# Second scores in half steps, two pair sums in four joined on GpSimd, and another spread of the first pass over the second

## The chip, the cores and the metric

The kernel runs on all 8 cores of one Trainium2 chip, each with one batch of two and one quarter of its 1024 tokens (256 tokens). The metric is the device time of the slowest core, in microseconds (us), as the median of several runs. The cores don't talk to each other.

## The reference, cut to what matters

A token block with two cross attentions and two feed-forward parts. The change lies in the second attention (16 heads of 32, over 2048 context rows, with a mask):

```python
q = _split_heads(query @ Wq + bq)
k = _split_heads(key @ Wk + bk)
v = _split_heads(value @ Wv + bv)
logits = jnp.einsum('bhqd,bhkd->bhqk', q, k) * scale
logits = logits + mask.astype(logits.dtype) * NEG
attn = jax.nn.softmax(logits, axis=-1)
out = jnp.einsum('bhqk,bhkd->bhqd', attn, v)
```

All is in float32.

## The kernel before, in words

Three stages follow each other: `first_stage` (first attention, the small feed-forward, keys and values of the second attention), `second_stage` (the softmax and the values of the second attention) and `third_stage` (the projection and the large feed-forward). The change lies in `second_stage`, which runs from about 200 to 309 us.

Its 16 heads are worked on as four **quads** of four heads. Each quad needs two passes over the 2048 keys:

- The **first pass** finds each row's maximum. A tile is one head, 128 tokens and 512 keys: one matmul into one PSUM bank (L1102, by `score_tile`), then a reduction of VectorE into `part_max` (L1238). A quad has 32 tiles. The tiles of quads 1 to 3 are spread over the periods of the quads before (`first_pass_order`, with counts in `QUAD1_SLOTS` and `LATER_SLOTS`; a triple is the number of tiles at a period's three places). Three banks (`FIRST`) are used in turn; tile i waits for the reduction of tile i-3. After the last tile, `shift_of` makes the shift of the exponent on VectorE: a reduction, a `tensor_scalar` (L1185), a copy (L1187) and a `scalar_tensor_tensor` (L1188). TensorE turns it (`turn`, L1267) and VectorE writes it into the queries (L1193), for which the next quad's first second-score matmul waits.
- The **second pass** has 16 steps to a quad. Step g: four matmuls of 256 columns, one for each head (L1296), into two banks; one exponent of ScalarE over both banks, 128x1024 (L1159), into one of four `probs` buffers; 16 records of values matmuls on columns of 32 (L1308). Two such pairs of banks alternate (`SECOND`), so a step waits for the exponent of the step before the last.
- The sum over the keys: GpSimd adds the probs of steps 2j and 2j+1 (`pair_sum`, L1137), and TensorE sums the result over partitions with ones (L1315, 8 records), into the same bank as the values. In the last quad VectorE adds instead (L1199, L1203), and joins pairs by twos.

A **period** p is two steps. TensorE's order in it is written out by hand in `tensor`: `second(2p)`, first tiles of place 0, `second(2p+1)`, tiles of place 1, `visit(p-1)` (the values of steps 2p-2 and 2p-1 and the sum of pair p-1), tiles of place 2. Quad u has the periods 8u to 8u+7; there are 32 periods. The instructions of every engine run in the order written, and all waits are semaphores: ScalarE's exponent of step g waits until pair (g-4)//2 is added and its values are done, since it overwrites these probs; GpSimd's pair j waits until the buffer of pair j-2 has been used. In periods 9, 17 and 25 VectorE also computes four reciprocals for the quad before (L1213), one behind each tile; GpSimd multiplies by them (L1143).

Of the kernel before, what the change touches and what calls it, by code (L numbers as in the profile page):

```python
# [11 lines left out]
ALU = mybir.AluOpType  # L12
# [13 lines left out]
KT = SK // P  # L26
# [258 lines left out]
def first_stage(nc, d, s, sh, m, sem):  # L285
# [528 lines left out]
    def tensor(pe):  # L814
# [65 lines left out]
        for step in ORDER:  # L880
# [104 lines left out]
            elif kind == "query1":  # L985
# [23 lines left out]
def first_pass_order():  # L1009

    beside = [[[], [], []] for _ in range(PERIODS)]
    before = []
    for u in range(1, QUADS):
        start = (u - 1) * QP
        tiles = [("tile", u, h, t, n) for h in range(HPQ) for t in range(QT) for n in range(NCH)]
        slots = QUAD1_SLOTS if u == 1 else LATER_SLOTS
        places = [(start + p, place) for p, counts in slots.items() for place, n in enumerate(counts) for _ in range(n)]
        if u == 1:  # L1020
            before, tiles = tiles[:LED], tiles[LED:]
        assert len(places) >= len(tiles)
# [3 lines left out]
    return before, beside  # L1026


def second_stage(nc, d, s, sh, m, sem):
# [22 lines left out]
    SHIFT_STEPS = 4  # L1052

    def pair_ready(j):

        return (pair_added, j + 1) if j < POOL_PAIRS else (pair_by_dve, j - POOL_PAIRS + 1)

    def pair_used(j):


        if j < POOL_PAIRS:
            return sums_done, j + 1
        i, second_of_two = divmod(j - POOL_PAIRS, 2)
        return (sums_done, POOL_PAIRS + i + 1) if second_of_two else (group_added, i + 1)

    def load_head(sp, head):

        quad, rows, slot = head // HPQ, slice(head % HPQ * HD, (head % HPQ + 1) * HD), head % HEAD_SLOTS
        if head >= HEAD_SLOTS:
            sp.wait_ge(second_done, KT * ((head - HEAD_SLOTS) // HPQ + 1))  # L1070
# [60 lines left out]
    def gpsimd(pool):  # L1131
        for j in range(POOL_PAIRS + SCALE_AT + 1):
            if j < POOL_PAIRS:
                pool.wait_ge(exp_done, 2 * j + 2)
                if j >= 2:
                    pool.wait_ge(*pair_used(j - 2))
                nc.gpsimd.tensor_tensor(pair_sum[j % 2][:, :, :], probs[2 * j % P_SLOTS][:, :, :],  # L1137
                                        probs[(2 * j + 1) % P_SLOTS][:, :, :], ALU.add).then_inc(pair_added, 1)
            if j % QP == SCALE_AT and j >= QP:
                u = j // QP - 1  # L1140
                pool.wait_ge(inverted, CHUNKS * (u + 1))
                pool.wait_ge(both_moved, u + 1)
                nc.gpsimd.tensor_tensor(o_all[:, u, :], both[:, 0:OWN], inverse[:, :], ALU.mult).then_inc(o_scaled, 1)  # L1143

    def scalar(act):
        def move_both(u):
            act.wait_ge(values_done, (u + 1) * KT)
            act.wait_ge(sums_done, (u + 1) * QP)
            if u > 0:
# [3 lines left out]
        for g in range(STEPS):  # L1153
            act.wait_ge(second_done, g + 1)
# [15 lines left out]
    def vector(dve):  # L1170
# [24 lines left out]
        def add_pairs(j):  # L1195

            dve.wait_ge(exp_done, 2 * j + 2)
            dve.wait_ge(*pair_used(j - 2))
# [16 lines left out]
        def divide_last():  # L1215

            u = QUADS - 1
            dve.wait_ge(sums_done, POOL_PAIRS + len(LAST_SUMS))
            dve.wait_ge(o_scaled, u)
# [41 lines left out]
    def tensor(pe):  # L1261
# [24 lines left out]
        def second(g):  # L1286
            u, kt = divmod(g, KT)
            if kt == 0 and u > 0:
                pe.wait_ge(first_read, first_at[("turn", u)] + 1)
            if g >= 2:  # L1290
                pe.wait_ge(exp_done, g - 1)
            else:
                pe.wait_ge(shift_moved, 1)
                pe.wait_ge(sh.act_done, ACT_AT[("v", NCH - 1, CT - 1)])
            for h in range(HPQ):
                last = mm(ps[:, SECOND[g % 2] + h // 2, h % 2 * OWN:(h % 2 + 1) * OWN],  # L1296
                          k_aug[(u * HPQ + h) % HEAD_SLOTS][:, cols(kt)], q_aug[u][:, h, :], start=True, stop=True)
            last.then_inc(second_done, 1)

        def values(g):  # L1300
            u, kt = divmod(g, KT)
            if kt == 0:
                pe.wait_ge(sh.act_done, ACT_AT[("v", NCH - 1, CT - 1)])
                if u > 0:
                    pe.wait_ge(both_moved, u)
            pe.wait_ge(exp_done, g + 1)
            for h in range(HPQ):
# [22 lines left out]
        def visit(p):  # L1330
# [3 lines left out]
            if p < POOL_PAIRS:  # L1334
                sum_pair(p)
            elif p > POOL_PAIRS + 1 and p % 2 == 0:
                sum_last((p - POOL_PAIRS) // 2 - 1)

        def last_visit():
# [4 lines left out]
            add_up(probs[(STEPS - 2) % P_SLOTS], LAST_SUM, 0, False, False)  # L1344
            pe.wait_ge(exp_done, STEPS)
            add_up(probs[(STEPS - 1) % P_SLOTS], LAST_SUM, 0, False, True).then_inc(sums_done, 1)
# [24 lines left out]
def third_stage(nc, d, out, sh, m, sem):  # L1371
# [92 lines left out]
    def tensor(pe):  # L1464
# [12 lines left out]
        def turn(t):  # L1477
            pe.wait_ge(ln_done, t + 1)
            if t == 0:
                pe.wait_ge(sh.exp_done, STEPS)  # L1480
            else:
# [140 lines left out]
```

## Time and profile before

| what | value |
|---|---|
| median of 3 runs | 341.91 us (341.56 to 342.31) |
| the profiled execution | 342.0 us |
| its span, slowest core (core 1) | 340.2 us |
| spans of the other cores | 338.8 to 339.8 us |
| granted TensorE clock | 1.00 on all cores |
| PE busy in the span | 325.6 us (96%) |
| DVE, ACT, POOL busy | 221.3, 149.1, 115.2 us |

PE is TensorE, DVE is VectorE, ACT is ScalarE, POOL is GpSimd. A row of the timeline gives start, duration (both us), engine, line and operation, what it writes and reads, and how many equal instructions it stands for; brackets give the idle time before it and what ended that. A merged row's duration runs from the first start to the last end. Matmuls overlap each other, so what one costs is the distance from its start to the start of what follows. The profiled execution is 0.09 us above the median.

### The profile page before, as it was taken

To read this page: it belongs to the slowest core of one execution; us is meant where nothing else is said; L and a number is where in the kernel's file an instruction comes from. 1 tells how busy PE (TensorE), PEld (TensorE's weight loads), DVE (VectorE), ACT (ScalarE), POOL (GpSimd) and SP (SyncE) were. 2 spreads that over 40 slices of the span, in tenths; PEclk is the share of its full clock that TensorE was granted. 3 is DMA by queue.
4 is the path that set the end of the run, shared out by engine and by line. 5 is a ranking of instruction groups with operands and counts; after the bars stand their busy time and mean duration, and the time that the engine had idled before them with its cause. 6 is when DMAs were issued, how large, how long until landed. Compare 5 with 4: busy or idle time off the path is not lost.

```text
span 340.2 us, 6286 instructions; the slowest of 8 cores (338.8 to 340.2 us)
## 1 busy us (share of the span) xinstructions
PE 325.6 (96%) x2373; PEld 256.0 (75%) x2373; DVE 221.3 (65%) x380; ACT 149.1 (44%) x234; POOL 115.2 (34%) x97
## 2 busy tenths in 40 slices
PE   1999999999999999999999999999999999999896
PEld 1798989898899987777888766667667666664795
DVE  5483855588737862644558898888877983885411
ACT  1373514304926451141311134566556555982463
POOL 5020301000760266560300007667657658200400
PEclk9999999999999999999999999999999999999999
DMA  6999999495999299850836119109505960000001
GB/s 171 312 313 297 107 218 346 106 212 143 122 251 220 101 189 215 201 106 0 176 94 144 54 52 191 31 18 228 131 0 142 308 204 0 2 2 0 4 15 49
DMA packets 24046, 46.56 MB, mean 137 GB/s; under 512 B 4778, under 2 KB 7850, under 8 KB 22332
## 3 DMA queue, kind: packets, MB, share of 16 engines
q1 hardware_dynamic: 23724, 46.14, 57.0%
q8 instruction: 20, 0.33, 0.4%
q14 instruction: 10, 0.08, 0.1%
q10 hardware_dynamic: 292, 0.01, 0.1%
HBM read 34.03 MB, written 8.93 MB: 126 GB/s over the span
## 4 chain that ended last, share of the span: by engine, by line
PE 88%; DVE 5%; POOL 2%; issue 1%; DMA 1%; ACT 1%; SPq 0%; DVEq 0%; POOLq 0%
PE ps L165 21%; PE ps L917 12%; PE ps L1102 9%; PE ps L1308 8%; PE ps L1296 8%; PE ps L877 7%; PE ps L951 7%; PE ps L1315 3%; DVE part_max L1238 3%; PE ps L894 3%; PE ps L1509 2%; PE ps L1503 2%; PE ps L1473 2%; PE ps L849 1%; DMA xs<-in_x 1%
## 5 line engine op out<-in xcount | busy, mean ns | idle before, releaser
L1159 ACT ACTIVATE exps<-ps 128x1024 f32<-128x1024 f32 x64 | 62.5, 1024 | 40.4 <-PE ps L1296 40.4
L1137 POOL TENSOR_TENSOR pair_sum<-exps,exps 128x1024 f32<-128x1024 f32 x24 | 57.3, 2386 | 65.3 <-ACT exps L1159 65.3
L1238 DVE TENSOR_REDUCE part_max<-ps 128x1 f32<-128x512 f32 x96 | 61.2, 680 | 12.6 <-PE ps L1102 12.2
L1102 PE MATMUL ps<-k_aug,q_aug 114*128 114x512 f32 x128 | 48.2, 430 | 1.8 <-DVE part_max L1238 0.9
L917 PE MATMUL ps<-w_kv,ctxT 128*128 128x512 f32 x192 | 48.5, 396 | 0.0
L165 PE MATMUL ps<-ctxT,w_kv 128*128 128x512 f32 x192 | 45.0, 391 | 0.0
L917 PEld LDWEIGHTS ps<-w_kv,ctxT 128*128 128x128 f32 x192 | 35.8, 188 | 8.5 <-issue 0.5
L1296 PEld LDWEIGHTS ps<-q_aug,k_aug 114*128 114x128 f32 x256 | 36.9, 188 | 6.8 <-issue 2.5
L165 PEld LDWEIGHTS ps<-ctxT,w_kv 128*128 128x128 f32 x192 | 35.6, 188 | 7.3
L1296 PE MATMUL ps<-q_aug,k_aug 114*128 114x256 f32 x256 | 40.2, 286 | 0.0
L1102 PEld LDWEIGHTS ps<-k_aug,q_aug 114*128 114x128 f32 x128 | 23.0, 188 | 16.0 <-DVE part_max L1238 12.2
L1308 PE MATMUL ps<-exps,v_sb 128*32 128x256 f32 x512 | 34.4, 385 | 0.0
L588 ACT ACTIVATE v_sb<-ps 128x512 f32<-128x512 f32 x16 | 9.5, 596 | 48.1 <-PE ps L917 48.1
L585 ACT ACTIVATE k_part<-ps,bk 128x512 fp32r<-128x512 f32 x16 | 10.9, 686 | 31.5 <-PE ps L165 28.7
L165 PEld LDWEIGHTS ps<-folded,ctxT 128*128 128x128 f32 x192 | 23.4, 189 | 0.2
L165 PE MATMUL ps<-folded,ctxT 128*128 128x258 f32 x192 | 23.5, 282 | 0.0
L785 DVE TENSOR_REDUCE early_max<-ps 128x1 f32<-128x1024 f32 x16 | 19.5, 1224 | 5.2 <-PE ps L1102 5.2
L1308 PEld LDWEIGHTS ps<-exps,v_sb 128*32 128x32 f32 x512 | 13.5, 109 | 12.4 <-issue 4.9
L737 DVE SCALAR_TENSOR_TENSOR k_part<-ps,bk,k_part 128x512 fp32r<-128x512 f32 x16 | 11.8, 739 | 16.9 <-ACT k_part L585 15.6
L951 PE MATMUL ps<-exps_high,ctx_high 128*128 128x258 f32 x64 | 18.3, 285 | 0.0
L951 PE MATMUL ps<-exps_high,ctx_low 128*128 128x258 f32 x64 | 18.1, 282 | 0.0
L951 PE MATMUL ps<-exps_low,ctx_high 128*128 128x258 f32 x64 | 18.0, 282 | 0.0
(199 smaller groups left out, 488.7 us busy)
## 6 DMA issues: line engine op xcount, KB each, us to landing
k_aug<-scratch_k SPq DMA_DIRECT2D x48, 256.0 KB
scratch_k<-k_part SPq DMA_DIRECT2D x32, 256.0 KB, 8.9
stage<-in_ctxT SPq DMA_DIRECT2D x4, 1024.0 KB, 16.9
stage<-in_ctx SPq DMA_DIRECT2D x4, 1024.0 KB, 9.3
q_aug<-q_part SPq DMA_DIRECT2D x48, 32.0 KB, 1.9
k_aug<-rows SPq DMA_DIRECT2D x10, 128.0 KB
w_q_v<-in_wq0T SPq DMA_DIRECT2D x4, 256.0 KB, 7.1
w_k<-in_wk SPq DMA_DIRECT2D x1, 1024.0 KB, 10.8
```

What stands on the lines that cost most here:

```text
L165: last = nc.tensor.matmul(out, w, x, start=(k == 0), stop=(k == len(pairs) - 1))
L737: v.scalar_tensor_tensor(out=k_part[1][slot % K_SLOTS][:, :], in0=ps[:, bank(step), :], scalar=bk1[:, step[2]:step[2] + 1], in1=k_part[0][ ...
L785: v.tensor_reduce(m.early_max[:, i // 2, i % 2:i % 2 + 1], ps[:, at:at + 2, :].rearrange("p n k -> p (n k)"), AX_X, ALU.max).then_inc(dve_ ...
L877: last = mm(out, w, x, start=(k == 0), stop=(k == len(pairs) - 1))
L917: last = mm(out, w, x, start=(j == 0), stop=(j == len(pairs) - 1))
L951: last = mm(ps[:, c, 0:NT], rows[a][:, k, cols(c)], exps[b][:, k, :], start=(n + k + i == 0), stop=(n == NCH - 1 and k == CT - 1 and i == ...
L1102: return nc.tensor.matmul(out, q_aug[u][:, h, cols(t)], k_aug[(u * HPQ + h) % HEAD_SLOTS][:, n * 512:(n + 1) * 512], start=True, stop=True)
L1137: nc.gpsimd.tensor_tensor(pair_sum[j % 2][:, :, :], probs[2 * j % P_SLOTS][:, :, :], probs[(2 * j + 1) % P_SLOTS][:, :, :], ALU.add).then_ ...
L1159: nc.scalar.activation(probs[g % P_SLOTS][:, :, :].rearrange("p (a b) q -> p a (b q)", a=2), ps[:, at:at + 2, :], ACT.Exp).then_inc(exp_do ...
L1238: v.tensor_reduce(part_max[:, h * QT + t, n:n + 1], ps[:, bank, :], AX_X, ALU.max).then_inc(first_read, 1)
L1296: last = mm(ps[:, SECOND[g % 2] + h // 2, h % 2 * OWN:(h % 2 + 1) * OWN], k_aug[(u * HPQ + h) % HEAD_SLOTS][:, cols(kt)], q_aug[u][:, h, : ...
L1308: last = mm(ps[h * HD:(h + 1) * HD, BOTH, 0:OWN], v_sb[kt // CT][:, kt % CT, (u * HPQ + h) * HD:(u * HPQ + h + 1) * HD], probs[g % P_SLOTS ...
```

## The change

1. `SECOND` becomes a ring of three single banks (2, 3, 5). A step is two halves of two heads each; every half has its own wait for the exponent that last used its bank, its own increment, and its own exponent of 128x512. In the last quad the halves go round six banks (2, 3, 5, 0, 1, 6).
2. `FIRST` has four banks (0, 1, 4, 6), and four tiles instead of three are led ahead of period 0.
3. In quads 0 to 2, GpSimd joins pairs 0 and 1 and pairs 4 and 5 of every quad with one more add of the same shape; TensorE sums a joined couple once, one visit later. A quad then has six sums, not eight.
4. `LATER_SLOTS` spreads the tiles otherwise, and the turn of the shift goes from place 0 of the quad's last period to place 1, behind the second step's scores.

```diff
-LED = 3
+POOL_GROUPS = (0, 4)
+LED = 4
-LATER_SLOTS = {-2: (0, 1, 1), -1: (1, 1, 1), 0: (1, 1, 1), 1: (1, 2, 1), 2: (2, 2, 1), 3: (2, 2, 1), 4: (2, 2, 1),
+LATER_SLOTS = {-2: (1, 1, 1), -1: (1, 1, 1), 0: (1, 2, 1), 1: (1, 1, 1), 2: (1, 2, 1), 3: (2, 2, 1), 4: (2, 2, 1),
                5: (2, 2, 1)}
...
-        beside[start + TURN_PERIOD][0].insert(0, ("turn", u))
+        beside[start + TURN_PERIOD][1].insert(0, ("turn", u))
...
+def group_of(j):
+    return next((j % QP - at + 1 for at in POOL_GROUPS if 0 <= j % QP - at < 2), 0)
+def sums_in_visit(p):
+    due = [p - 1] if p > 0 and group_of(p - 1) == 2 else []
+    return due + ([p] if group_of(p) == 0 else [])
...
-    FIRST, SECOND, BOTH, LAST_SUM = (0, 1, 4), (2, 5), 7, 4
+    FIRST, SECOND, BOTH, LAST_SUM = (0, 1, 4, 6), (2, 3, 5), 7, 4
+    LAST_RING, LAST_FROM = (2, 3, 5, 0, 1, 6), 2 * (STEPS - KT)
...
+                if group_of(j) == 2:
+                    pool.wait_ge(pair_added, j + 1)
+                    nc.gpsimd.tensor_tensor(pair_sum[j % 2][:, :, :], pair_sum[(j - 1) % 2][:, :, :],
+                                            pair_sum[j % 2][:, :, :], ALU.add).then_inc(pool_group_added, 1)
...
-            at = SECOND[g % 2]
-            nc.scalar.activation(probs[g % P_SLOTS][:, :, :].rearrange("p (a b) q -> p a (b q)", a=2),
-                                 ps[:, at:at + 2, :], ACT.Exp).then_inc(exp_done, 1)
+            for half in range(2):
+                act.wait_ge(second_done, 2 * g + half + 1)
+                nc.scalar.activation(probs[g % P_SLOTS][:, 2 * half:2 * half + 2, :].rearrange("p b q -> p (b q)"),
+                                     ps[:, half_bank(2 * g + half), :], ACT.Exp).then_inc(exp_done, 1)
...
-            for h in range(HPQ):
-                last = mm(ps[:, SECOND[g % 2] + h // 2, h % 2 * OWN:(h % 2 + 1) * OWN],
-                          k_aug[(u * HPQ + h) % HEAD_SLOTS][:, cols(kt)], q_aug[u][:, h, :], start=True, stop=True)
-            last.then_inc(second_done, 1)
+            for half in range(2):
+                used = half_bank_used(2 * g + half)
+                if used is not None:
+                    pe.wait_ge(exp_done, used + 1)
+                for h in (2 * half, 2 * half + 1):
+                    last = mm(ps[:, half_bank(2 * g + half), h % 2 * OWN:(h % 2 + 1) * OWN],
+                              k_aug[(u * HPQ + h) % HEAD_SLOTS][:, cols(kt)], q_aug[u][:, h, :], start=True, stop=True)
+                last.then_inc(second_done, 1)
...
         def sum_pair(j):
-            pe.wait_ge(*pair_ready(j))
+            if group_of(j) == 2:
+                pe.wait_ge(pool_group_added, groups_before(j) + 1)
+            else:
+                pe.wait_ge(*pair_ready(j))
...
             if p < POOL_PAIRS:
-                sum_pair(p)
+                for j in sums_in_visit(p):
+                    sum_pair(j)
```

The other lines of the diff only rescale semaphore counts.

## Rows read from the trace of the kernel before

**Rows 1.** The page, part 1: busy time, share, instructions of TensorE.
```profile
PE 325.6 (96%) x2373; PEld 256.0 (75%) x2373; DVE 221.3 (65%) x380; ACT 149.1 (44%) x234; POOL 115.2 (34%) x97
```
**Rows 2.** The page, part 5: busy us, mean ns | idle us before, releaser.
```profile
L1159 ACT ACTIVATE exps<-ps 128x1024 f32<-128x1024 f32 x64 | 62.5, 1024 | 40.4 <-PE ps L1296 40.4
L1137 POOL TENSOR_TENSOR pair_sum<-exps,exps 128x1024 f32<-128x1024 f32 x24 | 57.3, 2386 | 65.3 <-ACT exps L1159 65.3
L1238 DVE TENSOR_REDUCE part_max<-ps 128x1 f32<-128x512 f32 x96 | 61.2, 680 | 12.6 <-PE ps L1102 12.2
...
L588 ACT ACTIVATE v_sb<-ps 128x512 f32<-128x512 f32 x16 | 9.5, 596 | 48.1 <-PE ps L917 48.1
```
**Rows 3.** Timeline of TensorE, one period of five tiles (period 12): start, duration, work.
```profile
244.58 0.50 PE L1102 MATMUL ps<-k_aug,q_aug 114*128 114x512 f32 x1
244.92 0.63 PE L1296 MATMUL ps<-q_aug,k_aug 114*128 114x256 f32 x4
245.39 0.62 PE L1102 MATMUL ps<-k_aug,q_aug 114*128 114x512 f32 x2
245.85 0.63 PE L1296 MATMUL ps<-q_aug,k_aug 114*128 114x256 f32 x4
246.32 0.75 PE L1102 MATMUL ps<-k_aug,q_aug 114*128 114x512 f32 x2
247.00 1.07 PE L1308 MATMUL ps<-exps,v_sb 128*32 128x256 f32 x16
247.89 0.61 PE L1315 MATMUL ps<-pair_sum,ones 128*32 128x256 f32 x8
248.43 0.50 PE L1102 MATMUL ps<-k_aug,q_aug 114*128 114x512 f32 x1
```
**Rows 4.** Timeline of TensorE, last quad: a visit without a sum, then scores.
```profile
293.50 1.07 PE L1308 MATMUL ps<-exps,v_sb 128*32 128x256 f32 x16
294.50 1.22 PE L1296 MATMUL ps<-q_aug,k_aug 114*128 114x256 f32 x8
```
**Rows 5.** Timeline of TensorE, period 10: a tile behind the reciprocals of period 9.
```profile
238.86 0.50 PE L1102 MATMUL ps<-k_aug,q_aug 114*128 114x512 f32 x1 [0.45 <-DVE part_max L1238]
```
**Rows 6.** Timelines of GpSimd and TensorE: third quad's end, projection's start.
```profile
280.65 2.39 POOL L1137 TENSOR_TENSOR pair_sum<-exps,exps 128x1024 f32<-128x1024 f32 x1 [1.45 <-ACT exps L1159]
...
286.91 0.64 PE L1315 MATMUL ps<-pair_sum,ones 128*32 128x256 f32 x8 [0.34 <-POOL pair_sum L1137]
287.48 1.22 PE L1296 MATMUL ps<-q_aug,k_aug 114*128 114x256 f32 x8
...
308.97 7.13 PE L1473 MATMUL ps<-wo,o_all 128*128 128x512 f32 x16
```
**Rows 7.** Timeline of ScalarE, first stage: four of 128x512 back to back.
```profile
22.55 2.18 ACT L531 ACTIVATE ctxT<-stage 128x512 fp32r<-128x512 f32 x4
```
**Rows 8.** Timelines of GpSimd and VectorE, a shift made while GpSimd adds.
```profile
222.50 2.37 POOL L1137 TENSOR_TENSOR pair_sum<-exps,exps 128x1024 f32<-128x1024 f32 x1 [1.45 <-ACT exps L1159]
...
223.43 1.47 DVE L1185 TENSOR_SCALAR shift_hi<-row_max 128x8 fp32r<-128x8 f32 x1
224.94 0.17 DVE L1187 COPY shift<-shift_hi 128x8 f32<-128x8 f32 x1
225.02 0.16 DVE L1188 SCALAR_TENSOR_TENSOR shift<-row_max,shift_hi 128x8 f32<-128x8 f32 x1
```
**Rows 9.** Timeline of VectorE, first stage: an add beside GpSimd, and one alone.
```profile
120.63 1.23 DVE L764 TENSOR_TENSOR w_o_low<-stage,w_o_high 128x512 fp32r<-128x512 f32 x1 [1.01 <-ACT w_o_high L559]
...
123.53 0.68 DVE L764 TENSOR_TENSOR w_o_low<-stage,w_o_high 128x512 fp32r<-128x512 f32 x1
```
**Rows 10.** Timelines of TensorE and GpSimd: quad 1's first scores, pair 13, quad 2's.
```profile
229.83 0.63 PE L1296 MATMUL ps<-q_aug,k_aug 114*128 114x256 f32 x4
...
251.46 2.37 POOL L1137 TENSOR_TENSOR pair_sum<-exps,exps 128x1024 f32<-128x1024 f32 x1 [1.46 <-ACT exps L1159]
...
259.04 0.63 PE L1296 MATMUL ps<-q_aug,k_aug 114*128 114x256 f32 x4
```

More of the change, by code:

```diff
@@ L1024, in first_pass_order, with groups_before @@
             beside[p][place].append(tile)
-        beside[start + TURN_PERIOD][0].insert(0, ("turn", u))
+        beside[start + TURN_PERIOD][1].insert(0, ("turn", u))
     return before, beside
+def group_of(j):
+    return next((j % QP - at + 1 for at in POOL_GROUPS if 0 <= j % QP - at < 2), 0)
+def groups_before(j):
+    return sum(group_of(i) == 2 for i in range(j))
+def sums_in_visit(p):
+    due = [p - 1] if p > 0 and group_of(p - 1) == 2 else []
+    return due + ([p] if group_of(p) == 0 else [])
+SUMS = [j for p in range(POOL_PAIRS) for j in sums_in_visit(p)]
+QUAD_SUMS = len(SUMS) // (QUADS - 1)
 def second_stage(nc, d, s, sh, m, sem):
     ps = sh.ps
-    FIRST, SECOND, BOTH, LAST_SUM = (0, 1, 4), (2, 5), 7, 4
+    FIRST, SECOND, BOTH, LAST_SUM = (0, 1, 4, 6), (2, 3, 5), 7, 4
+    LAST_RING, LAST_FROM = (2, 3, 5, 0, 1, 6), 2 * (STEPS - KT)
     k_aug, q_aug, v_sb, probs, pair_sum, o_all = m.k_aug, m.q_aug, m.v_sb, m.exps, m.pair_sum, m.o_all
@@ L1043, in second_stage @@
     pair_added, pair_by_dve, group_added = sem("pair_added"), sem("pair_by_dve"), sem("group_added")
+    pool_group_added = sem("pool_group_added")
     sums_done, both_moved, inverted = sem("sums_done"), sem("both_moved"), sem("inverted")
@@ L1052, in second_stage, with half_bank, half_bank_used @@
     SHIFT_STEPS = 4
+    def half_bank(i):
+        return LAST_RING[(i - LAST_FROM) % len(LAST_RING)] if i >= LAST_FROM else SECOND[i % len(SECOND)]
+    def half_bank_used(i):
+        return next((j for j in range(i - 1, -1, -1) if half_bank(j) == half_bank(i)), None)
     def pair_ready(j):
@@ L1061, in pair_used @@
         if j < POOL_PAIRS:
-            return sums_done, j + 1
+            return (pool_group_added, groups_before(j) + 1) if group_of(j) == 1 else (sums_done, SUMS.index(j) + 1)
         i, second_of_two = divmod(j - POOL_PAIRS, 2)
-        return (sums_done, POOL_PAIRS + i + 1) if second_of_two else (group_added, i + 1)
+        return (sums_done, len(SUMS) + i + 1) if second_of_two else (group_added, i + 1)
     def load_head(sp, head):
@@ L1069, in load_head @@
         if head >= HEAD_SLOTS:
-            sp.wait_ge(second_done, KT * ((head - HEAD_SLOTS) // HPQ + 1))
+            sp.wait_ge(second_done, 2 * KT * ((head - HEAD_SLOTS) // HPQ + 1))
         else:
@@ L1133, in gpsimd @@
             if j < POOL_PAIRS:
-                pool.wait_ge(exp_done, 2 * j + 2)
+                pool.wait_ge(exp_done, 2 * (2 * j + 2))
                 if j >= 2:
@@ L1147, in move_both @@
             act.wait_ge(values_done, (u + 1) * KT)
-            act.wait_ge(sums_done, (u + 1) * QP)
+            act.wait_ge(sums_done, (u + 1) * QUAD_SUMS)
             if u > 0:
@@ L1153, in scalar @@
         for g in range(STEPS):
-            act.wait_ge(second_done, g + 1)
             if g >= P_SLOTS:
@@ L1195, in add_pairs @@
         def add_pairs(j):
-            dve.wait_ge(exp_done, 2 * j + 2)
+            dve.wait_ge(exp_done, 2 * (2 * j + 2))
             dve.wait_ge(*pair_used(j - 2))
@@ L1217, in divide_last @@
             u = QUADS - 1
-            dve.wait_ge(sums_done, POOL_PAIRS + len(LAST_SUMS))
+            dve.wait_ge(sums_done, len(SUMS) + len(LAST_SUMS))
             dve.wait_ge(o_scaled, u)
@@ L1289, in second @@
                 pe.wait_ge(first_read, first_at[("turn", u)] + 1)
-            if g >= 2:
-                pe.wait_ge(exp_done, g - 1)
-            else:
+            if g == 0:
                 pe.wait_ge(shift_moved, 1)
                 pe.wait_ge(sh.act_done, ACT_AT[("v", NCH - 1, CT - 1)])
-            for h in range(HPQ):
-                last = mm(ps[:, SECOND[g % 2] + h // 2, h % 2 * OWN:(h % 2 + 1) * OWN],
-                          k_aug[(u * HPQ + h) % HEAD_SLOTS][:, cols(kt)], q_aug[u][:, h, :], start=True, stop=True)
-            last.then_inc(second_done, 1)
+            elif g == STEPS - KT:
+                pe.wait_ge(first_read, sh.first_count)
+            for half in range(2):
[6 more added lines that the diff above has]
+                last.then_inc(second_done, 1)
         def values(g):
@@ L1305, in values @@
                     pe.wait_ge(both_moved, u)
-            pe.wait_ge(exp_done, g + 1)
+            pe.wait_ge(exp_done, 2 * (g + 1))
             for h in range(HPQ):
@@ L1344, in last_visit @@
             add_up(probs[(STEPS - 2) % P_SLOTS], LAST_SUM, 0, False, False)
-            pe.wait_ge(exp_done, STEPS)
+            pe.wait_ge(exp_done, 2 * STEPS)
             add_up(probs[(STEPS - 1) % P_SLOTS], LAST_SUM, 0, False, True).then_inc(sums_done, 1)
@@ L1479, in turn @@
             if t == 0:
-                pe.wait_ge(sh.exp_done, STEPS)
+                pe.wait_ge(sh.exp_done, 2 * STEPS)
             else:
```

## Prediction, made before the changed kernel was run

> **What bounds the kernel now.** I read the share of busy time first, then the costliest groups, then the timelines of all engines over the second stage. TensorE is busy for 96% of the span [rows 1]; ScalarE and GpSimd wait mostly for scores and exponents [rows 2]. The timeline shows how full TensorE really is. In period 12 [rows 3] the distances between starts are: first tile 0.34, step 0.47, two tiles 0.46, step 0.47, two tiles 0.68, values 0.89, sum 0.54, in all 3.85 us. A tile therefore costs 0.23 and a step 0.47. The first tile behind the narrow matmuls of a sum costs 0.11 more, and the change to the values costs about 0.10. Values followed by scores take 1.00 where no sum lies between [rows 4], against 0.89 + 0.54 = 1.43 with one, so one sum is worth 0.43. A period of k tiles and s sums then needs **2.15 + 0.23k + 0.43s** us of TensorE; for period 12 that is 3.73, so only 0.12 of its 3.85 us is a wait for the bank of a tile. The worst such wait is behind the reciprocals, 0.45 us of an empty TensorE [rows 5]; it recurs once in the next quad.
>
> I write T for the end of a pair's exponents, as GpSimd's adds show it: they start 0.07 after it.
>
> **The change, part by part.**
>
> *Fewer sums.* 2 in each of 3 quads: 6 x 0.43 = 2.6 us off TensorE. They lie on its path.
>
> *Four tile banks.* One more tile, 0.6 us of VectorE's work, may lie between the engines. That covers the 0.45 us behind the reciprocals, twice, and the 0.12 of the full periods, about 12 times: 0.9 + 1.4 = 2.3 us at most. A reduction's price (0.68, [rows 2]) doesn't change, nor does the number of tiles. The fourth led tile sits beside VectorE's first shift, and saves nothing by itself.
>
> *Half exponents.* The trace has no exponent of 128x512. ScalarE's nearest rows: 0.596 for a PSUM copy of that shape [rows 2], and 2.18 for four back to back, which is 0.52 from start to start [rows 7]. A pair of steps now takes 2 x 1.02 [rows 2] and will take 0.52 x 3 + 0.60 = 2.15 (bound above: 4 x 0.60 = 2.4). Both fit into periods of 2.8 us and more. But three single banks are fewer than two pairs. The second half of step 2p+1 now needs the exponent of the first half of step 2p. Those scores are ready 0.43 after the step starts, the exponent ends at 1.03, and with 0.08 for the signal the matmul may start at 1.11. Where one tile lies between the steps, TensorE would be there at 0.47 + 0.23 + 0.23 = 0.93: it waits 0.18. With two tiles it would be there at 1.16 and does not wait. Five periods of a quad have one tile between: 0.9 us in a quad. If the cover of the tiles is gone (periods 22 and 23) it is 0.4 each.
>
> *The last quad.* Six half banks uncouple TensorE from ScalarE. From step 48 TensorE needs 8 x 2.04 (two steps, the change of 0.10, values of 1.00 behind which no tile comes) + 4 x 0.43, and some 2.4 for the last visit (three blocks like a sum and two halves of a values visit), 20.4 us, where the trace shows 308.97 - 287.48 = 21.5 until the projection. ScalarE would need 8 x 2.1 and some 1.1 for its two other operations there, 17.9 us: enough, since the last visit lies behind its end. Gain 0.9; at the upper price of 0.60 for every half it is a loss of 1.4.
>
> *GpSimd.* Each joined add is another 2.39 us [rows 2] on the one queue that adds all pairs, right between pair 5 (pair 1) of a quad and the next. What queues behind it: pair 6, for which TensorE's double visit and ScalarE's overwriting of probs wait. Count from T of pair 5: pair done at 2.5, join at 5.0, pair 6 at 7.4. Before, with gaps of 1.45 between adds [rows 6, 10], nobody waited except once, 0.34. By the formula, TensorE now reaches the sum of pair 6 at about 7.0, since the two visits before have no sum. So the visit waits about 0.5 us at the end of a quad, and about 0.2 behind pairs 0 and 1. At the end of the third quad there are no tiles left and the chain is plainly GpSimd's: T of pair 21 was 280.65 - 0.07, and step 48 started 6.9 later [rows 6]; now pair 22 is added at 7.45 and its sum takes 0.5: 8.0. That loses 1.1, and the faster tiles and fewer sums of the periods before it only get the kernel to this point sooner.
>
> *The shift beside GpSimd.* This decides. VectorE's small `tensor_scalar` took 1.47 instead of 0.17 us, and ended as GpSimd's add did, 222.50 + 2.37 = 224.87 [rows 8]. An add of VectorE with two SBUF inputs took 1.23 beside GpSimd and 0.68 alone [rows 9]. The reductions from PSUM are not touched. Before, GpSimd mostly rested about 1.4 us between adds [rows 6, 10], so copy and `scalar_tensor_tensor` ran free at 224.94. Now the join starts just there. The shift's first operation asks at T + 2.0, gets through at 2.5, and the copy asks 0.07 after GpSimd's end, in a tie with the join. I take it that at least one of the two operations loses it and waits until 5.0, and that both are through before pair 6's add, which first waits for the join's own signal.
>
> The Trainium skill, page "SBUF — State Buffer", section "Who interferes with whom", says that `copy` and `tensor_scalar` in their two-port mode, and any VectorE operation with two SBUF inputs, take a port pair shared with GpSimd for the whole instruction, and that the later one fully blocks. The trace agrees for the first and third kind; no row shows the copy.
>
> While VectorE is held until T + 5.1, the tiles of the next quad (a to d) are issued into the four banks and wait. They are reduced at 0.61 each until 7.6, the turn's product (1.23) ends at 8.9, and the next quad's first step starts, after the double visit, at about 9.4. Before, it started 259.04 - 251.39 = 7.65 after T [rows 10].
>
> *The turn moved back* leaves 2.5 us from turn to the next quad instead of 2.9; the product needs up to 2.1. It costs nothing alone, and with the shift late it is part of the 9.4. The DMA queue is untouched.
>
> **The sum,** by the starts of steps 16, 32 and 48 (229.83, 259.04, 287.48, [rows 6, 10]) and the projection's (308.97), against the profiled 342.0:
> - to step 16: two sums and the bank save 1.5 by the middle, the join of pairs 4 and 5 and the shift take it back: **+1.0**.
> - to step 32: 8 x 2.15 + 32 x 0.23 + 6 x 0.43 + 0.1 for the turn = 27.3, with 0.9 for half banks, 0.3 for GpSimd and 1.5 for shift and GpSimd together 30.0, against 29.2: **+0.8**.
> - to step 48: until T of pair 21 20.6, then 8.0, 28.6 against 28.4: **+0.2**.
> - to the end: **-0.9**.
>
> Sum +1.1: 343.1. The profiled execution is 0.1 above the median, so the forecast is **343.0 us**.
>
> **The rivals.**
> 1. *Both operations are held, one after the other.* The copy waits for the join and the `scalar_tensor_tensor` for pair 6's add: shift ready at T + 7.5. Then the turn, four reductions and the product follow: next quad at 11.4, 3.8 later than before; at steps 16, 32, 48 +3.4, +2.8 and +1.8, with -0.9: +7.1, **349.0**. For it: the page's rule, read as taking turns; against it: the 0.08 for which pair 6 waits on the join's signal.
> 2. *The shift is not held at all* (both slip in before the join): next quad at T + 8.4. Sum 0 - 0.2 + 0.2 - 0.9 = -0.9, **341.0**. For it: copy 0.07 after GpSimd's end is as early as the join can be.
> 3. *Faster clearly,* the other side: as 2, and the half banks don't make TensorE wait, because tile banks or the first exponent's earlier start (0.43 instead of 0.67 behind the step) absorb it. Twelve waits of 0.18 go: another -2.1, **338.9**. It decides if exponents of halves take under 0.45 us, or if TensorE is late anyway.
> 4. *ScalarE becomes the bound of the last quad* at 0.60 for every half: +1.4 instead of -0.9, **345.3**. Against it: back to back rows of 0.52.
> 5. *GpSimd's extra adds cost more than the shape says* or the change leaves quads as they were: both small; they are in the range.
>
> **How the numbers follow.** 0.2% is 0.7 us, about what a measurement of this kernel can tell from none. Chances: forecast 0.38, rival 1 0.18, rival 2 0.20, rival 3 0.14, rival 4 0.10. Within 0.2% lie about a fifth of the forecast's cases and half of rival 2's: same 0.19. Faster: rival 3, half of rival 2 and a little of the forecast, 0.28. Slower: the rest, 0.53. The range runs from rival 3 to just short of rival 1's full price, which holds only if all three shifts are held twice: 339.0 to 348.5.
>
> **What would show it.** Right: in the period after pairs 5, 13 and 21 GpSimd's adds follow each other without a gap over three adds; the copy or the `scalar_tensor_tensor` of the shift takes over 2 us; the double visit waits for `pair_sum`; the third quad's end is as long as before or longer; the last quad is shorter by about 1 us, with halves of 0.5 to 0.6. Wrong: shift operations of 0.17 us all through, or step 32 less than 29 us behind step 16. I would be most wrong if GpSimd's queue had slack that I have not seen.

## The result, and the profile after

The changed kernel takes **343.87 us** (343.52 to 344.78, 6 runs), against 341.81 us before on the same chip: ratio **1.0061, 95% interval 1.0047 to 1.0075**. It is slower by 2.1 us. The forecast was 343.0 us, slower, with a range of 339.0 to 348.5. The profiled execution took 343.89 us, with a span of 342.2 us, 2.0 above the 340.2 of before. In some executions, of either kernel, the cores of one or both dies ran at a lower clock and took longer; every ratio below compares undisturbed executions alone.

The page of the changed kernel, part 1 and part 5 [rows 1, 2]:

```profile
PE 326.2 (95%) x2325; PEld 256.1 (75%) x2325; DVE 228.6 (67%) x380; ACT 153.0 (45%) x298; POOL 129.3 (38%) x103
...
L1198 ACT ACTIVATE exps<-ps 128x512 f32<-128x512 f32 x128 | 66.3, 604 | 34.8 <-PE ps L1339 34.2
L1172 POOL TENSOR_TENSOR pair_sum<-exps,exps 128x1024 f32<-128x1024 f32 x24 | 57.1, 2382 | 53.3 <-ACT exps L1198 49.8
L1277 DVE TENSOR_REDUCE part_max<-ps 128x1 f32<-128x512 f32 x96 | 60.5, 680 | 9.0 <-PE ps L1137 8.4
```

TensorE has 48 instructions fewer, the six sums, and is busy no less. GpSimd's six joins are 14.1 us more work. VectorE has the same 380 instructions and is busy 7.3 us longer: some of them were held, as shown below. A half exponent takes 0.604 us.

Who waited for whom in the second stage, before and after: total us, times, longest. PEld is TensorE's weight load; it stands in front of the matmul, so most waits show there. Before:

```profile
PEld ps L1102 <- DVE part_max L1238: 12.2, 35, 0.8
PEld ps L1296 <- ACT exps L1159: 1.6, 4, 0.4
```

After:

```profile
PEld ps L1137 <- DVE part_max L1277: 8.0, 20, 0.5
PEld ps L1339 <- ACT exps L1198: 7.0, 20, 0.5
PEld ps L1358 <- POOL pair_sum L1172: 1.9, 3, 1.1
```

The waits for tile banks shrank from 12.2 to 8.0 us (not all of it time lost, since a load may wait while a matmul runs), and waits of the second scores for exponents grew from 1.6 to 7.0. One wait was traded for another.

The timeline of TensorE after, first the second step of period 12, then periods 14 to 16:

```profile
246.26 0.75 PE L1339 MATMUL ps<-q_aug,k_aug 114*128 114x256 f32 x4
246.85 0.63 PE L1137 MATMUL ps<-k_aug,q_aug 114*128 114x512 f32 x2
...
253.28 0.97 PE L1339 MATMUL ps<-q_aug,k_aug 114*128 114x256 f32 x4
254.09 0.39 PE L1137 MATMUL ps<-k_aug,q_aug 114*128 114x512 f32 x1
254.42 1.07 PE L1351 MATMUL ps<-exps,v_sb 128*32 128x256 f32 x16
255.42 0.50 PE L1137 MATMUL ps<-k_aug,q_aug 114*128 114x512 f32 x1
...
257.37 0.32 PE L1306 MATMUL ps<-ident,shift 128*112 128x128 f32 x1
257.97 0.50 PE L1137 MATMUL ps<-k_aug,q_aug 114*128 114x512 f32 x1 [0.28 <-DVE part_max L1277]
258.40 1.07 PE L1351 MATMUL ps<-exps,v_sb 128*32 128x256 f32 x16
259.29 1.05 PE L1358 MATMUL ps<-pair_sum,ones 128*32 128x256 f32 x16
260.26 0.50 PE L1137 MATMUL ps<-k_aug,q_aug 114*128 114x512 f32 x1
260.61 0.63 PE L1339 MATMUL ps<-q_aug,k_aug 114*128 114x256 f32 x4
```

The second step of period 14 costs 254.09 - 253.28 = 0.81 us instead of 0.47 [rows 3]. Its period's exponents and the weight load of its second half stand in the timelines of ScalarE and of the loads:

```profile
253.10 2.07 ACT L1198 ACTIVATE exps<-ps 128x512 f32<-128x512 f32 x4 [1.34 <-PE ps L1339]
253.75 0.30 PEld L1339 LDWEIGHTS ps<-q_aug,k_aug 114*128 114x128 f32 x2 [0.28 <-ACT exps L1198]
```

The bracketed wait of TensorE at 257.97 is for VectorE. The timelines of GpSimd and VectorE in the same stretch show why VectorE is late:

```profile
251.83 2.38 POOL L1172 TENSOR_TENSOR pair_sum<-exps,exps 128x1024 f32<-128x1024 f32 x1 [1.46 <-ACT exps L1198]
254.30 2.40 POOL L1176 TENSOR_TENSOR pair_sum<-pair_sum,pair_sum 128x1024 f32<-128x1024 f32 x1
256.84 2.37 POOL L1172 TENSOR_TENSOR pair_sum<-exps,exps 128x1024 f32<-128x1024 f32 x1
...
253.73 0.52 DVE L1224 TENSOR_SCALAR shift_hi<-row_max 128x8 fp32r<-128x8 f32 x1
254.28 0.17 DVE L1226 COPY shift<-shift_hi 128x8 f32<-128x8 f32 x1
254.36 2.36 DVE L1227 SCALAR_TENSOR_TENSOR shift<-row_max,shift_hi 128x8 f32<-128x8 f32 x1
256.64 2.47 DVE L1277 TENSOR_REDUCE part_max<-ps 128x1 f32<-128x512 f32 x4
259.14 1.23 DVE L1232 TENSOR_TENSOR q_aug<-ps,block 16x1024 fp32r<-16x1024 f32 x1
```

The `scalar_tensor_tensor`, 0.16 us alone [rows 8], takes 2.36 and ends with GpSimd's join, at 256.7. The copy began 0.02 us before the join did and took its usual 0.17. The same pattern stands at all three quads' ends; in the first one the `tensor_scalar` was held too, for 2.02 us, by the add before the join.

End of the third quad and of the stage, TensorE:

```profile
288.07 0.61 PE L1358 MATMUL ps<-pair_sum,ones 128*32 128x256 f32 x8
289.35 0.64 PE L1358 MATMUL ps<-pair_sum,ones 128*32 128x256 f32 x8 [0.66 <-POOL pair_sum L1172]
289.92 1.22 PE L1339 MATMUL ps<-q_aug,k_aug 114*128 114x256 f32 x8
...
310.98 3.27 PE L1520 MATMUL ps<-wo,o_all 128*128 128x512 f32 x7
```

Step 48 starts 289.92 - 281.87 = 8.05 us after the end of pair 21's exponents (GpSimd's add begins at 281.94); before it was 6.9 [rows 6].

The stretches between the starts of steps 0, 16, 32, 48 and the projection are the best measure of what changed, since they agree on all cores:

| stretch | before | forecast | after |
|---|---|---|---|
| step 0 to 16 | 29.2 | +1.0 | 29.9 (+0.7) |
| step 16 to 32 | 29.2 | +0.8 | 30.1 (+0.9) |
| step 32 to 48 | 28.4 | +0.2 | 29.3 (+0.9) |
| step 48 to projection | 21.5 | -0.9 | 21.1 (-0.4) |
| **step 0 to projection** | **108.3** | **+1.1** | **110.4 (+2.1)** |

### The profile page after: what moved, and what is told of

Read it like the earlier page. It is cut to its first block, busy times and chain, and to the rows that moved or that the text cites. A ratio compares the mean times of both kernels' runs of the same rounds, so it can differ in the third digit from the quotient of the medians.

```text
span 342.2 us, 6259 instructions; the slowest of 8 cores (341.2 to 342.2 us)
## 1 busy us (share of the span) xinstructions
PE 326.2 (95%) x2325; PEld 256.1 (75%) x2325; DVE 228.6 (67%) x380; ACT 153.0 (45%) x298; POOL 129.3 (38%) x103
## 4 chain that ended last, share of the span: by engine, by line
PE 85%; DVE 6%; POOL 3%; ACT 3%; DMA 1%; issue 1%; DVEq 0%; ACTq 0%; POOLq 0%
PE ps L165 21%; PE ps L917 12%; PE ps L1137 8%; PE ps L1351 8%; PE ps L877 7%; PE ps L951 7%; PE ps L1339 7%; PE ps L1358 3%; PE ps L894 3%; DVE part_max L1277 3%; PE ps L1556 2%; PE ps L1550 2%; PE ps L1520 2%; ACT exps L1198 2%; POOL pair_sum L1172 1%; DVE shift L1227 1%
## 5 line engine op out<-in xcount | busy, mean ns | idle before, releaser
L1198 ACT ACTIVATE exps<-ps 128x512 f32<-128x512 f32 x128 | 66.3, 604 | 34.8 <-PE ps L1339 34.2
L1277 DVE TENSOR_REDUCE part_max<-ps 128x1 f32<-128x512 f32 x96 | 60.5, 680 | 9.0 <-PE ps L1137 8.4
L1137 PE MATMUL ps<-k_aug,q_aug 114*128 114x512 f32 x128 | 46.9, 420 | 1.4 <-issue 0.6
L1339 PEld LDWEIGHTS ps<-q_aug,k_aug 114*128 114x128 f32 x256 | 38.4, 188 | 10.5 <-ACT exps L1198 7.0
L1339 PE MATMUL ps<-q_aug,k_aug 114*128 114x256 f32 x256 | 44.3, 294 | 1.3 <-ACT exps L1198 0.6
## 6 DMA issues: line engine op xcount, KB each, us to landing
w_k<-in_wk SPq DMA_DIRECT2D x1, 1024.0 KB, 10.2
```

What stands on the lines that cost most here:

```text
L1137: return nc.tensor.matmul(out, q_aug[u][:, h, cols(t)], k_aug[(u * HPQ + h) % HEAD_SLOTS][:, n * 512:(n + 1) * 512], start=True, stop=True)
L1198: nc.scalar.activation(probs[g % P_SLOTS][:, 2 * half:2 * half + 2, :].rearrange("p b q -> p (b q)"), ps[:, half_bank(2 * g + half), :], A ...
L1277: v.tensor_reduce(part_max[:, h * QT + t, n:n + 1], ps[:, bank, :], AX_X, ALU.max).then_inc(first_read, 1)
L1339: last = mm(ps[:, half_bank(2 * g + half), h % 2 * OWN:(h % 2 + 1) * OWN], k_aug[(u * HPQ + h) % HEAD_SLOTS][:, cols(kt)], q_aug[u][:, h, ...
```

## The experiments

The last line of this table, taken on every core, differs by 0.2 us at most between the cores of one execution, except in a3 and a4, where the clock fell on some of them. So each experiment is told by it too; called **the stage** below: 108.3 us before, 110.3 after (110.4 on the slowest core, above).

| kernel | the stage, us | ratio to before (95%) |
|---|---|---|
| the change | 110.3 | 1.0061 (1.0047 to 1.0075) |
| a1: without joins | 109.9 | 1.0057 (1.0039 to 1.0074) |
| a2: shift without its last operation | 109.5 | 1.0043 (1.0026 to 1.0060) |
| b1: shift in one reduction | 109.5 | 1.0041 (1.0025 to 1.0057) |
| c3: turn back at place 0 | 110.5 | 1.0073 (1.0048 to 1.0097) |
| a3: fourth bank to the half steps | 111.1 or 112.4 | 1.0153 (1.0114 to 1.0192) |
| a4: before, with joins alone | 111.8 or 113.4 | 1.0147 (1.0121 to 1.0174) |
| b4: before, shift in one reduction | 108.4 | 1.0001 (0.9989 to 1.0013) |
| c1: before, half steps in four banks alone | 107.8 | 0.9983 (0.9969 to 0.9998) |
| d1: before, new tile counts and turn alone | 106.9 | 0.9964 (0.9950 to 0.9978) |
| b2: four half banks, no joins, shift in one reduction | 106.5 | 0.9952 (0.9933 to 0.9970) |
| c2: b2 with one join in a quad | 106.8 | 0.9954 (0.9937 to 0.9972) |
| b3: b2 with two joins, earlier | 107.6 | 0.9973 (0.9961 to 0.9984) |

### a1: the joins taken out of the change

```diff
-POOL_GROUPS = (0, 4)
+POOL_GROUPS = ()
```

> The changed kernel without GpSimd's joined adds (POOL_GROUPS empty: eight sums a quad again), all else as changed. Theory A: the joins give back what they save. They save 6 x 0.43 = 2.6 us of TensorE and cost, in the changed kernel's trace, about 1.2 and 0.6 us of waits for the held shift (quads 0 and 1) and 0.85 us of waits for pair 22's add, with some 0.3 us behind pairs 0 and 1. So the time stays near the changed kernel's: 343.7 us, 343.0 to 344.5, the last operation of the shift takes 0.16 us each time, and nobody waits for GpSimd. Rival R: the joins are all of the loss; without them the kernel is no slower than before: 341.5 us.

344.02 us, ratio 1.0057. The six sums are back, 2.6 us of TensorE, and the stage is 0.4 us *shorter*. So if a sum is worth 0.43, the joins cost about 3.0 and save 2.6; theory A stands, rival R falls. And 1.6 us of the loss remain without any join. The waits of this kernel say where:

```profile
PEld ps L1339 <- ACT exps L1198: 6.6, 19, 0.5
```

### a2 and b1: a shift that can't be held

a2 takes the last operation away; the low half of the shift is zero there:

```diff
-            v.scalar_tensor_tensor(out=shift_parts[:, :, 1], in0=row_max[:, :], scalar=-1.0,
-                                   in1=shift_hi[:, :].bitcast(F32), op0=ALU.mult, op1=ALU.subtract
-                                   ).then_inc(shift_step, 1)
```

> The changed kernel without the scalar_tensor_tensor of the shift (L1227). It leaves out the low half of the shift, which is zero instead; the softmax doesn't depend on the shift's last bits. Theory A: the only held operation goes (2.4 us of VectorE at each quad's end), but the double visit then waits for pair 6's own add, which isn't any earlier: the gain is about 0.5 us at the ends of quads 0 and 1 and nothing at the third: 343.0 us, 342.3 to 343.5. Rival S: the held shift is the loss itself, 1.2 to 1.5 us at each of three quads: 340 to 341 us.

b1 leaves one reduction, which in these traces GpSimd never held:

```diff
-            v.tensor_reduce(row_max[:, :], (part_max if u else m.early_max)[:, :, :], AX_X, ALU.max
+            v.tensor_reduce(shift_parts[:, :, 0], (part_max if u else m.early_max)[:, :, :], AX_X, ALU.max
                             ).then_inc(shift_step, 1)
...
-                nc.gpsimd.memset(m.block[:, :], 1.0).then_inc(block_made, 1)
+                nc.gpsimd.memset(m.block[:, :], -1.0).then_inc(block_made, 1)
```

> The changed kernel with a shift that VectorE makes in one reduction: the maximum goes straight into the tile that is turned, the minus sign sits in the mask of the product, and the low half is left out (zero; the softmax doesn't depend on it). No operation of the shift is left that GpSimd can hold. Theory A: the held shift is worth little beside what GpSimd's own queue costs; from step 0 to the projection 109.4 us (changed 110.3, before 108.3), time 343.1 us, 342.5 to 343.5. Rival S (the shift is the loss): below 342.0.

Measured 343.86 and 343.57 us, both just above the ranges expected, while b1's stage is as expected; it is 109.5 us in both, 0.8 less than in the change. Rival S falls: the held shift is worth 0.8 us, 0.4 at the end of each of the first two quads and nothing at the third's. What takes its place stands in b1's timeline of TensorE, end of the first quad:

```profile
227.13 0.27 PE L1299 MATMUL ps<-ident,shift 128*112 128x128 f32 x1
...
228.44 0.61 PE L1351 MATMUL ps<-pair_sum,ones 128*32 128x256 f32 x8
229.60 0.64 PE L1351 MATMUL ps<-pair_sum,ones 128*32 128x256 f32 x8 [0.54 <-POOL pair_sum L1172]
```

The turn no longer waits; the second sum of the double visit now waits for pair 6, which GpSimd adds last of three adds in a row. In the changed kernel that add, at the second quad's end, lasted until 256.84 + 2.37 = 259.21 and the two sums began at 259.29, so GpSimd was nearly as late as the shift. Two waits lay on top of each other, and freeing one gave the smaller part.

### a4: the joins alone, on the kernel before

```diff
+POOL_GROUPS = (0, 4)
...
+                if group_of(j) == 2:
+                    pool.wait_ge(pair_added, j + 1)
+                    nc.gpsimd.tensor_tensor(pair_sum[j % 2][:, :, :], pair_sum[(j - 1) % 2][:, :, :],
+                                            pair_sum[j % 2][:, :, :], ALU.add).then_inc(pool_group_added, 1)
```

> The kernel before with the joined adds of GpSimd alone (banks, steps, tiles and turn as before). Theory A: the sums save 2.6 us, but GpSimd's queue and the held shift take more at each quad's end: next quad's first step 8.8 us behind the fifth pair instead of 7.65, and 8.0 instead of 6.9 in the third quad: 343.5 us, 342.3 to 344.8; a shift operation takes over 2 us. Rival R: joins alone are pure gain here, since they cost only GpSimd's idle time: 339.3 us.

347.23 us. Rival R falls and the direction is theory A's, but the size is not: +3.5 us in the stage on two cores, +4.8 to +5.3 on the other six. The quads' ends are nearly as expected: on core 1, which kept full clock, step 16 comes 8.95 us behind the end of pair 5's exponents (expected 8.8), and step 48 comes 8.06 behind those of pair 21 (8.0). It is the saving that is missing. In period 10 the visit without its sum takes 1.00 us instead of 1.44, but the steps and tiles in front of it take 3.12 instead of 2.70, since TensorE waits the longer for VectorE behind the reciprocals; from step 16 to the end of pair 13's exponents 21.6 us pass, as before. So with joins alone 6.1 us are spent for 2.6, where a1 found 3.0: what a join costs depends on the waits that stand beside it. The rest is the clock. The timeline of TensorE on a core of the second kind, end of the first quad:

```profile
225.29 0.63 PE L1324 MATMUL ps<-q_aug,k_aug 114*128 114x256 f32 x4
227.22 0.29 PE L1295 MATMUL ps<-ident,shift 128*112 128x128 f32 x1 [1.30 <-DVE shift L1216]
...
228.87 1.90 PE L1336 MATMUL ps<-exps,v_sb 128*32 128x256 f32 x16
230.52 1.95 PE L1343 MATMUL ps<-pair_sum,ones 128*32 128x256 f32 x16
```

The values take 1.90 instead of 1.07 us and the two sums 1.95 instead of 1.05. The windows of the same core, one microsecond each (columns: length of the window, busy time of TensorE, its weight loads, VectorE, ScalarE, GpSimd, then the granted clock, DMA share and GB/s):

```profile
228.00:229.00 1.00, 1.00 (x10) 0.71 (x13) 0.97 (x2) 0.26 (x1) 1.00 (x1) 0.98 0.00 0
229.00:230.00 1.00, 1.00 (x12) 0.47 (x11) 0.97 (x2) 0.77 (x1) 0.56 (x1) 0.50 0.67 131
230.00:231.00 1.00, 1.00 (x16) 0.49 (x12) 0.85 (x2) 0.00 (x0) 0.00 (x0) 0.50 0.80 238
...
232.00:233.00 1.00, 1.00 (x12) 0.56 (x5) 0.06 (x1) 0.00 (x0) 1.00 (x1) 0.81 1.00 246
```

After the empty 1.3 us the granted clock is 0.50 (1.2 instead of 2.4 GHz) for some 3.4 us. That costs 113.4 - 111.8 = 1.6 us on the cores where it falls; the two others have the same waits and full clock. The DMA traffic that sets in at the same time isn't what parts them: the two others have it too (0.53 and 0.70 of DMA share in the window in which it starts, then about 1), and core 4, whose clock fell at 287 us, had next to none. A long wait of TensorE can be paid twice.

### a3: the fourth bank given to the half steps

```diff
-    FIRST, SECOND, BOTH, LAST_SUM = (0, 1, 4, 6), (2, 3, 5), 7, 4
-    LAST_RING, LAST_FROM = (2, 3, 5, 0, 1, 6), 2 * (STEPS - KT)
+    FIRST, SECOND, BOTH, LAST_SUM = (0, 1, 4), (2, 3, 5, 6), 7, 4
+    LAST_RING, LAST_FROM = (2, 3, 5, 6, 0, 1), 2 * (STEPS - KT)
-LED = 4
+LED = 3
```

> The changed kernel with the fourth bank given to the half steps (ring of 2, 3, 5, 6) and three banks and three led tiles for the first pass. Theory A: step 2p+1 costs 0.81 us with one tile before it and 0.58 with two, against 0.47, since its second half waits for the first exponent of the period; that is 5 x 0.34 + 3 x 0.11 = 2.0 us a quad. With four half banks every such step costs 0.47 again. Part of it comes back as waits for GpSimd (pair 6 is no earlier) and for the three tile banks (about 1 us in all): 341.2 us, 340.2 to 342.3. Rival T: the fourth tile bank is worth as much as the half bank: no change, 343.5 to 344.5.

347.03 us: 3.2 us slower than the change where I expected 2.7 us less. TensorE shows why, on a core where the clock fell too:

```profile
225.19 0.63 PE L1339 MATMUL ps<-q_aug,k_aug 114*128 114x256 f32 x4
227.36 0.50 PE L1137 MATMUL ps<-k_aug,q_aug 114*128 114x512 f32 x1 [1.54 <-DVE part_max L1277]
```

With one tile bank less, the held shift stops TensorE for 1.54 us at a tile before it even reaches the turn, and the clock falls behind it on seven of eight cores (the eighth has the same wait, full clock and a stage of 111.1). The banks' own effect was buried under this, so a3 decides nothing on them. Two causes that share a place must be parted, which b2 does.

### b2: the same with no join and no shift to hold

The edits of a1, a3 and b1 together.

> As b1 (shift in one reduction), without joined adds, and with the fourth bank given to the half steps (three tile banks, three led tiles). Theory H: the waits of the ring of three half banks (about 2 us a quad in quads 0 to 2) are what is left of the loss once joins are away (109.9 us from step 0 to the projection); without them and with the tile banks' waits of before (some 1.5 us) it is 106.5 us, time 340.1 us, 339.3 to 341.2: faster than before. Rival T: tile banks and half banks are worth the same, and the half exponents cost by their number: 342.5 to 344.

**340.29 us, ratio 0.9952**; the stage is 106.5 where 106.5 was expected. Against a1, which has three half banks, four tile banks and the old shift, the stage is 3.5 us shorter. b2 changes three things against a1 at once; that it is the bank and not the shift is shown by b4 and d1, below. A step costs 0.47 again:

```profile
252.94 0.64 PE L1332 MATMUL ps<-q_aug,k_aug 114*128 114x256 f32 x4
253.42 0.40 PE L1137 MATMUL ps<-k_aug,q_aug 114*128 114x512 f32 x1
```

and TensorE's waits for tile banks are 10.2 us in the list, little more than the 8.0 of the changed kernel. The fourth bank is worth far more to the half steps than to the tiles.

### b4: the one-operation shift on the kernel before

> The kernel before with the shift in one reduction alone (low half left out, as b1). Both theories: in the kernel before, the shift is held once by 1.3 us and TensorE doesn't wait for it: no change, 341.9 us, 341.5 to 342.2. If it is faster than 341.3, the shift lies on the path already before the change.

Ratio 1.0001 (0.9989 to 1.0013), the stage 108.4. Before the change the shift is off the path.

### c1 and d1: what in b2 makes it faster

c1 is before with the half steps alone, in four banks and in six in the last quad; d1 is before with the new `LATER_SLOTS` and the turn at place 1 alone, with whole steps.

> The kernel before with the half steps alone, in a ring of four single banks (2, 3, 5, 6) and of six in the last quad; three tile banks, three led tiles, tile counts, turn, shift and sums as before. Theory H: all of b2's gain comes from the half steps with a fourth bank; the new tile counts, the later turn and the other shift add nothing: 106.5 us from step 0 to the projection (before 108.3), 340.2 us, 339.8 to 340.8. Rival: the tile counts and the later turn carry part of it: 341.0 to 341.9.

> The kernel before with the new tile counts and the turn at place 1 alone: whole steps, whole exponents, three tile banks, eight sums a quad. c1 (half steps alone) took 107.85 us from step 0 to the projection, b2 (half steps with the new counts, the later turn and the one-operation shift) 106.45. Theory P: the new counts themselves save these 1.4 us, as the period behind the reciprocals has one tile less: 106.9 us, 340.6 us, 340.2 to 341.0. Rival: they do so only with half steps: 341.6 to 342.2.

c1: ratio 0.9983, the stage 107.8, 0.5 us less than before and not 1.8: theory H falls in this part. d1: **340.56 us, ratio 0.9964**, the stage 106.9, as expected. So 1.4 us of b2's gain are the tile counts (with the turn, which was not tried apart from them here), and 0.5 the half steps.

The four stretches say where. With half steps in four banks the first three quads last as long as with whole ones: c1 has 29.2, 29.2 and 28.4 like before, and b2 has 29.4, 28.5 and 27.5 like d1. The 0.5 lies in the last quad alone, 21.1 us instead of 21.5. The counts save 0.7 and 1.0 us in the second and third quad, and cost 0.2 in the first. And a1 differs from d1 only in its half steps with three half banks and four tile banks: its first three quads take 88.9 us against 85.4, with the same shift, counts and turn. Since half steps in four banks cost nothing there, these 3.5 us are the way the banks are dealt out.

The waits behind the reciprocals tell where the counts save: c1 still has the row of before [rows 5],

```profile
238.17 0.50 PE L1137 MATMUL ps<-k_aug,q_aug 114*128 114x512 f32 x1 [0.45 <-DVE part_max L1277]
```

while in d1 period 10 has one tile less, and the two tiles at that place stand together, 0.55 us before the values:

```profile
237.29 0.63 PE L1296 MATMUL ps<-q_aug,k_aug 114*128 114x256 f32 x4
237.76 0.63 PE L1102 MATMUL ps<-k_aug,q_aug 114*128 114x512 f32 x2
238.31 1.07 PE L1308 MATMUL ps<-exps,v_sb 128*32 128x256 f32 x16
```

### b3 and c2: is there a place for joins?

On b2, with `POOL_GROUPS = (0, 3)` and `(0,)`.

> As b2, with joined adds again, but of pairs 0, 1 and 3, 4 of a quad, so that the second join lies a period earlier than in the changed kernel. Theory A with H: the sums save 2.6 us against b2, and GpSimd's queue gives back 0.4 to 1.0 at each quad's end, mostly in the third, which has no tiles at its end: time 339.0 us, 338.0 to 340.5. Rival G: any second join in a quad keeps GpSimd's queue on the path; no faster than b2 or slower than it: 340.5 to 342.

> As b2, with one joined add a quad, of pairs 0 and 1, far from the quad's end. It saves 3 x 0.43 = 1.3 us of sums. Theory A: GpSimd gives back about 0.5 us a quad there, since the visit that needs pair 2 comes about 2 x 3.3 us after pair 1 and GpSimd needs three adds and the scaling first: 339.9 us, 339.4 to 340.5. Rival G: any join gives back all that it saves or more: 340.3 to 341.2.

b3: 341.42 us, the stage 1.1 us longer than b2's; here rival G stands. c2: 340.45 us, which both ranges allow, ratio 0.9954; its stage is 0.3 us longer than b2's, on every core, so there too the join isn't paid back. What the weight loads of TensorE's sums waited for GpSimd is the last figure, b2, c2, b3:

```profile
L1351 PEld LDWEIGHTS ps<-pair_sum,ones 128*32 128x32 f32 x224 | 7.1, 110 | 5.5 <-POOL pair_sum L1172 1.1
```
```profile
L1351 PEld LDWEIGHTS ps<-pair_sum,ones 128*32 128x32 f32 x200 | 6.1, 110 | 6.8 <-POOL pair_sum L1172 3.1
```
```profile
L1351 PEld LDWEIGHTS ps<-pair_sum,ones 128*32 128x32 f32 x176 | 5.1, 110 | 8.4 <-POOL pair_sum L1172 5.7
```

Three joins save 1.3 us and add 2.0 of waits; six save 2.6 and add 4.6. The stage grows by less than the differences, 0.3 and 1.1 us, as part of such waits lies beside running matmuls. GpSimd adds a pair in 2.39 us and rests about 1.45 between two adds at most, so a join makes it late for the next pair at each place tried. Joins wholly in the middle of a quad, where a period of five tiles lasts 3.85 us, were not tried.

### c3: the turn put back

```diff
-        beside[start + TURN_PERIOD][1].insert(0, ("turn", u))
+        beside[start + TURN_PERIOD][0].insert(0, ("turn", u))
```

> The changed kernel with the turn back at place 0 of the quad's last period. Theory A: the shift is ready only 5 us behind pair 5 of a quad, and TensorE now reaches the turn some 1.0 us before that instead of about 0.4: it waits longer at each quad's end, 1 to 2 us in all, and on cores whose granted clock falls to half behind such a wait, as in a4, some 1.7 us more: 344.8 to 347.5 us. Rival: the turn's place doesn't matter: 343.9.

344.44 us, the stage 0.2 us longer than the change's; the ratios can't be told apart. That is below the range of theory A and nearer to its rival: TensorE does wait longer in one piece,

```profile
226.76 0.29 PE L1306 MATMUL ps<-ident,shift 128*112 128x128 f32 x1 [0.93 <-DVE shift L1227]
```

but what follows is the product and the double visit, which are late either way, and the clock stays at 1.00 here. The later turn is worth little by itself; it keeps the empty time short.

## Why the forecast was right, and where it was not

- **A sum is worth 0.43.** In the trace after, values without a sum take 255.42 - 254.42 = 1.00 as in [rows 4], and 260.26 - 258.40 = 1.86 with two, 0.43 for each. That all six lie on TensorE's path was too simple: in a4 one of them came back as a longer wait for VectorE.
- **GpSimd's queue.** Right in mechanism, and in size in the third quad: three adds with gaps of 0.1 us, the double visit waiting in front of pair 6 (0.66 us of empty TensorE), and 8.05 us from pair 21 to step 48 where I had 8.0. In the first two quads the expected 0.5 us in front of the double visit's sums is absent, since the shift was as late; b1 brings it out, 0.54.
- **The shift is held.** Right, and in the form I took: at least one operation loses the tie with the join, and both are through before pair 6's add. It was the `scalar_tensor_tensor`, for 2.36 us; rivals 1 to 3 fall. I called it what decides, and there I was wrong: a2 and b1 price it at 0.8 us of the 2. By the Trainium skill, page "SBUF — State Buffer", section "Who interferes with whom", a VectorE operation with two SBUF inputs contends with a GpSimd one that reads SBUF, and the later one fully blocks until the first is done. The trace agrees: 2.36 us, ending with the join's 2.40. That the copy contends too is left open, as it always began just before the join. (Of the kinds that the prediction lists, rows 8 and 9 show the `tensor_scalar` and the one with two inputs.)
- **The quad's end with the shift late** was priced too high: 9.4 us from the exponents of pair 5 or 13 to the next quad's first step, and it is 8.85 in both (230.51 - 221.66, 260.61 - 251.76). The shift was ready at 5.0 as forecast and the product ended at 8.6 instead of 8.9, but the double visit ran meanwhile, and the step started 0.24 behind the product, not 0.5.
- **The ring of three half banks** is the term that was mis-sized: I gave 0.18 us for a step with one tile before it and nothing with two. The trace has 0.81 - 0.47 = 0.34 and 246.85 - 246.26 - 0.47 = 0.12. In a quad that is 5 x 0.34 + 3 x 0.12 = 2.1 us instead of 0.9. Two things were left out. The first exponent starts 0.52 us behind the step (253.10 - 252.58), not 0.43. And the second half starts with its weight load in the open: the load begins at 253.75 and the next tile comes 0.34 later, at 254.09, where two matmuls alone take 0.23. So the matmul starts 1.28 behind the step and not 1.11. From step 16 to the end of pair 13's exponents the forecast has 30.0 - 9.4 = 20.6 us, and it is 21.25 (251.76 - 230.51). The ring also ate what the fourth tile bank gave: a period of five tiles lasts 249.18 - 245.33 = 3.85 us, as before. With four half banks the loss of 3.5 us is gone (a1 against b2 and d1).
- **The last quad** gained 0.4 instead of 0.9. I had priced two steps and values at 2.04; they take 2.15 (294.64 to 296.79), as the two steps with the change to the values take 1.15 and not 1.04. ScalarE was as priced: twelve half exponents in 6.25 us, 0.52 each, so rival 4 falls.
- **Four tile banks and the tile counts.** I had put the end of the wait behind the reciprocals down to the fourth bank and no time to the new counts. d1 reverses this: the counts, with the turn and with three banks, save 1.4 us. This part of the change is good by itself, and was hidden under the rest.

So the sign was right and the size came out near, in part by luck. The half banks were too cheap by 3 x (2.1 - 0.9) = 3.6 us over the stage; against it stand two quads' ends too dear by 0.55 each, and tile counts to which I had given nothing. In the stretch from step 16 to 32 the 0.65 too little before that point and the 0.55 too much behind it cancel almost wholly. The missing 1.0 us stands where nothing cancelled: 0.7 in the third quad, 0.5 in the last.

## What to carry to other kernels

Before giving an idle engine more work, look at the time between two of its operations and not at its busy share: GpSimd was idle 66% of the span, and a second 2.39 us add had no gap to go into. A ring cut into finer pieces needs as much room as before: three banks of half steps in place of four banks for two whole steps put ScalarE's latency on TensorE's path. And undo the parts of a mixed change one by one: here one part was worth 1.4 us, one 0.5, one -0.4, and the way the banks were dealt out -3.5, which together give 2.0 of the 2.1 us lost.

## What was not expected of the hardware

- A VectorE operation on 128x8 elements took 2.36 us, fifteen times its own 0.16, beside a GpSimd add of SBUF tensors.
- Behind 1.30 and 1.54 us of empty TensorE the granted clock fell to 0.50 for 3.4 us, on six of eight cores in a4 and seven in a3, at 1.2 to 1.7 us each. Behind 0.93 us in c3 and 1.04 in a4 it didn't. Nor did it on two cores of a4 and one of a3, whose waits were as long as the others', and on one core of a4 it fell only behind the third quad's wait of 1.53 us, behind which the other seven kept full clock: such a wait can bring the fall and need not. What parts the cores is open.
